# An attention and feed-forward pass: contexts assembled by transfers, and the parts of queries and keys made by GpSimd

## What was changed

**Contexts.** ScalarE copies the bank whole: the even group's at n % 8 == 4 into `ctx_raw`, the odd group's at n % 8 == 0 (next pair's first step) into a new tile `ctx_odd`. SP brings the rows together in SBUF by 12 transfers of 16 partitions each per pair: 4 for the even denominators (n % 8 == 5), then, at n % 8 == 1, 4 for the odd denominators and 4 for the odd contexts. The three VectorE instructions and the masks go. The last context product of a turn is made within step 0 of the next turn.

**Queries and keys.** For the blocks made in the turns, ScalarE writes the single-precision sum into `qk_sum` and frees the bank; GpSimd converts it to the high part and subtracts for the low part; SP's fills wait for GpSimd.

**Order.** The inversion's two halves are set between and after the exponentials of steps 2, 10, 20 and 26; the transposes "x" come first in steps 13 to 16 (before: last in 12 to 15), and ScalarE's and VectorE's work on them is first too. Statistics of the input rows go to steps 0 and 2 (before 1 and 2), moments are split over two steps, output rows are normalised in steps 20 to 23, the rounding jobs have other steps. In the last turn the feed-forward's weights are loaded in 4 + 4 + 4 pieces in steps 15 to 26, and VectorE's 12 conversions are three per step in steps 28 to 31.

```diff
-    MAGIC_AT, SUM_AT, BIG_AT, ROUND_AT, STORE_AT = (
-        (2, 7, 12, 22, 27), (3, 8, 13, 23, 28), (4, 9, 14, 24, 29), (5, 11, 15, 25, 30), (6, 12, 16, 26, 31))
+        (6, 10, 14, 20, 26), (7, 11, 15, 23, 29), (8, 12, 16, 24, 30), (9, 13, 18, 25, 31), (10, 14, 19, 26, 31))
...
+        def denominators_even(k):
+            slot = k % O % 2
+            sp.wait_ge(c0_out, k + 1)
+            if k > 1:
+                sp.wait_ge(c_l, k - 1)
+            for j in range(GH):
+                lo = 2 * D * j
+                sp.dma_start(den[lo:lo + D, slot, :], ctx_raw[lo + D:lo + 2 * D, slot, :]).then_inc(den_even, 16)
+
+        def contexts_together(k):
+            slot = k % O % 2
+            sp.wait_ge(c1_out, k + 1)
+            for j in range(GH):
+                lo = 2 * D * j
+                sp.dma_start(den[lo + D:lo + 2 * D, slot, :], ctx_odd[lo:lo + D, :]).then_inc(den_odd, 16)
+            sp.wait_ge(den_even, (k + 1) * GH * 16)
+            for j in range(GH):
+                lo = 2 * D * j
+                sp.dma_start(ctx_raw[lo + D:lo + 2 * D, slot, :], ctx_odd[lo + D:lo + 2 * D, :]).then_inc(ctx_in, 16)
...
                         fill(b + later, g)
+                if n % 8 == 5:
+                    denominators_even(b * O + n // 8)
+                if n % 8 == 1 and b * O + n // 8:
+                    contexts_together(b * O + n // 8 - 1)
                 if n % T == 1:
...
+                if last and 15 <= n < 15 + 2 * KC:
+                    name, c = ("gate", "up")[(n - 15) // KC], (n - 15) % KC
+                    rows, dst = ((gate_d, ffn.gate_q), (up_d, ffn.up_q))[(n - 15) // KC]
+                    sp.dma_start(dst[:, c, :], rows[c * P:c * P + P, :]).then_inc(ffn.w_in[name], 16)
+                if last and 23 <= n < 23 + DOWN_PARTS:
...
+        def parts(n, item):
+            number, part = qk_number(n, item), 2 * "qk".index(item[0])
+            pool.wait_ge(side_free, side_at[item, n] + 1)
+            refilled(pool, n, item[1])
+            pool.tensor_copy(qkT[:, part, :], qk_sum[:]).then_inc(qk_high, 1)
+            pool.wait_ge(qk_high, number + 1)
+            pool.tensor_tensor(qkT[:, part + 1, :], qk_sum[:], qkT[:, part, :], ALU.subtract).then_inc(qk_l, 1)
...
+            if in_turn(n, item):
+                if qk_number(n, item) > 0:
+                    act.wait_ge(qk_l, qk_number(n, item))
+                act.activation(qk_sum[:], bank[:], ACT.Identity, bias=b_qk[:, part // 2, i:i + 1]).then_inc(side_free, 1)
+                return
...
-            act.mul(ctx_raw[:, o % 2, :], cps[:], half_mask[:, 0:1]).then_inc(c0_out, 1)
-            act.mul(den[:, o % 2, :], cps[:], half_mask[:, 1:2]).then_inc(c0_out, 1)
+            act.copy(ctx_raw[:, o % 2, :], cps[:]).then_inc(c0_out, 1)
+
+        def contexts_odd(k):
+            act.wait_ge(pv_done, PV0 + (2 * k + 2) * T)
+            if k > 0:
+                act.wait_ge(ctx_in, k * GH * 16)
+                act.wait_ge(den_odd, k * GH * 16)
+            act.copy(ctx_odd[:], cps[:]).then_inc(c1_out, 1)
...
-            act.wait_ge(den_sh, k + 1)
+            act.wait_ge(den_even, (k + 1) * GH * 16)
+            act.wait_ge(den_odd, (k + 1) * GH * 16)
...
-                if n in (10, 20, 26):
-                    o = (10, 20, 26).index(n)
-                    invert(b * O + o, o)
+                inverted = {2: b * O - 1, 10: b * O, 20: b * O + 1, 26: b * O + 2}.get(n, -1)
+                refined = {3: b * O - 1, 11: b * O, 21: b * O + 1, 28 if last else 27: b * O + 2}.get(n, -1)
...
+                    if j == 1 and inverted >= 0:
+                        invert(inverted, inverted % O)
+                    if j == 1 and refined >= 0:
+                        refine(refined, refined % O)
+                    if j == 3 and inverted >= 0:
+                        invert_back(inverted)
+                if n % 8 == 0 and b * O + n // 8:
+                    contexts_odd(b * O + n // 8 - 1)
...
-            dve.scalar_tensor_tensor(den[:, o % 2, :], cps[:], half_mask[:, 0:1], den[:, o % 2, :], ALU.mult, ALU.add).then_inc(c1_out, 1)
...
-            dve.scalar_tensor_tensor(ctx_raw[:, o % 2, :], cps[:], half_mask[:, 1:2], ctx_raw[:, o % 2, :], ALU.mult, ALU.add).then_inc(c1_out, 1)
...
-            dve.stream_shuffle(den[:, o % 2, :], den[:, o % 2, :], [(i + D) % 32 for i in range(32)]).then_inc(den_sh, 1)
...
+                if items and items[0][0][0] == "x":
+                    rot_item(items[0][1], items[0][0])
+                    items = items[1:]
...
-                    if u == 0 and n:
-                        contexts(b, n - 1)
+                    if u == 0 and b * STEPS + n:
+                        contexts(*divmod(b * STEPS + n - 1, STEPS))
...
-            contexts(b, STEPS - 1)
```

More of the change, by code:

```diff
@@ L43, with aggregate, sums @@
 AGGR = 7
-def aggregate(dve, n, T, width, stats, mean, spread, varpe, stat_done, step_done, half=0.5):
+def aggregate(dve, *args):
+    sums(dve, *args)
+    spreads(dve, *args)
+def sums(dve, n, T, width, stats, mean, spread, varpe, stat_done, step_done, half=0.5):
     dve.wait_ge(stat_done, n * T + T)
@@ L52, in aggregate, with spreads @@
     dve.tensor_tensor(spread[:, 2, :], stats[:, :, 2], stats[:, :, 5], ALU.add).then_inc(step_done, 1)
+def spreads(dve, n, T, width, stats, mean, spread, varpe, stat_done, step_done, half=0.5):
     dve.wait_ge(step_done, n * AGGR + 2)
@@ L176, in attention_pass @@
     ctx_raw = keep("ctx_raw", [P, 2, S])
+    ctx_odd = keep("ctx_odd_groups", [P, S])
     den = keep("denominators", [P, 2, S])
@@ L273, in rot_step @@
         if XT0 <= n < XT0 + T and b < B - 1:
-            out.append((("x", n - XT0), b + 1))
+            out.insert(0, (("x", n - XT0), b + 1))
         if n >= STEPS - T and b == B - 1:
@@ L324, in of_next, with in_turn, qk_number, refilled @@
         return 1 if n >= NEXT else 0
+    FIRST_QK = 4
+    def in_turn(n, item):
+        return n > 0 or item not in ahead
+    def qk_number(n, item):
+        return (n * O + item[1]) * 2 + "qk".index(item[0]) - FIRST_QK
     def filled(n, g):
         return (n * (G // SETS) + g // SETS + 1) * FILL
+    def refilled(engine, n, i):
+        for g in (2 * i - 2, 2 * i - 1):
+            if g >= 0:
+                engine.wait_ge(stack_in[g % SETS], filled(n, g))
+            elif n > 0:
+                engine.wait_ge(stack_in[g % SETS], filled(n - 1, g + G))
     def slots(g):
@@ L364, in attention_pass @@
     XS = 1024.0
+    DOWN_PARTS = 4
     shared = Shared()
@@ L787, in stats, with moments @@
             dve.bn_stats(norms[name]["stats"][:, t, :], rows[:, t, :]).then_inc(ln_stat[name], 1)
-        def moments(name, n):
+        def moments(name, n, parts=(sums, spreads)):
             a = norms[name]
-            aggregate(dve, n, T, H, a["stats"], a["mean"], a["spread"], a["varpe"], ln_stat[name], ln_step[name], -0.5)
+            for part in parts:
+                part(dve, n, T, H, a["stats"], a["mean"], a["spread"], a["varpe"], ln_stat[name], ln_step[name], -0.5)
         def normalise(name, rows, done, n, t):
@@ L932, in turn @@
                     first_rows()
-                if last and n == 24:
-                    dve.wait_ge(ffn.w_in["down"], 16)
-                    for f in range(ffn.F):
-                        dve.tensor_copy(ffn.down_q[:, f, :], ffn.down_in[:, f, :]).then_inc(ffn.down_ready, 1)
                 if last and n == 27:
@@ L941, in turn @@
                                           ffn.norms["in"]["rstd"][:, t:t + 1], ALU.subtract, ALU.mult).then_inc(ffn.xn_ready, 1)
-                for k, (item, of) in enumerate(items):
+                k = -1
+                for item, of in items:
                     reduce_maxima(of, item)
-                    if k == 0 and before:
+                    if item[0] == "x":
+                        continue
+                    k += 1
+                    if k == 0 and before and before[0][0] in "vo":
                         take(before[1], before[0])
@@ L948, in turn @@
                         stats("out", y, before[0][1])
-                    if n in (1, 2) and k in (1, 2) and not last:
-                        t = 2 * (n - 1) + k - 1
+                    if n in (0, 2) and k in (1, 2) and not last:
+                        t = n + k - 1
                         if t == 0:
@@ L953, in turn @@
                         stats("in", x_rows, t)
-                    if n == 3 and k == 1 and not last:
-                        moments("in", b + 1)
-                    if n == 18 and k == 1 and b:
-                        moments("out", b - 1)
-                    if n % 8 == 0 and n and k == 1:
-                        denominators_odd(b, n // 8 - 1)
-                    if n % 8 == 0 and n and k == 2:
-                        contexts_odd(b, n // 8 - 1)
-                    if n % 8 == 1 and n > 1 and k == 0:
-                        shuffle(n // 8 - 1)
+                    if n in (3, 4) and k == 1 and not last:
```

(8 more changed lines are left out.)

89 lines of the change are left out of this document (42 added, 47 removed).

## The program it belongs to

```
xn = layernorm(x);  q, k, v = heads(xn Wq + bq), heads(xn Wk + bk), heads(xn Wv + bv)
x = x + layernorm(heads_joined(softmax(q k^T / 4) v) Wo + bo)
xn = layernorm(x);  f = silu((xn fp8(gate_w)) gate_s) * ((xn fp8(up_w)) up_s)     (512 -> 1536)
x = x + layernorm((f fp8(down_w)) down_s)                                        (1536 -> 512)
```

## Baseline

| | us |
|---|---|
| runs of the kernel | 1712.39, 1712.83, 1716.59 (median 1712.83) |
| the profiled execution | 1714.72, span 1712.9, granted clock 0.977 |
| busy in the span | PE 1585.2, DVE 1191.8, ACT 908.0, POOL 619.7 |
| moved by DMA | 105.63 MB, 62 GB/s in the mean |

### Profiler output for the unedited kernel

The page is one execution under the profiler, slowest core; times in us unless marked ns, Lnnn a source line. Parts: engine busy times, 40 slices in busy tenths (PEclk is TensorE's granted clock), DMA queues, the critical chain, the costliest instruction groups (busy, mean ns, idle before and its releaser), DMA issues.

```text
span 1712.9 us, 22893 instructions
## 1 busy us (share of the span) xinstructions
PE 1585.2 (93%) x8266; PEld 728.8 (43%) x8266; DVE 1191.8 (70%) x2200; ACT 908.0 (53%) x1624; POOL 619.7 (36%) x504
## 2 busy tenths in 40 slices
PE   4899999999999999999999999879999999999996
PEld 3433333333334334333333433215555555555553
DVE  6698898898888888888888888764254353353433
ACT  3177676666766767767767766672222222222221
POOL 4124343533633542542443352143332232232331
PEclk9799999999999999999999999979999999999998
DMA  3412212312211312321221121510201201201110
GB/s 115 102 37 72 52 45 71 88 50 65 79 56 50 97 35 60 91 55 51 84 73 49 46 81 41 164 56 19 87 25 50 74 25 49 75 25 50 50 50 25
DMA packets 81740, 105.63 MB, mean 62 GB/s; under 512 B 16214, under 2 KB 46934, under 8 KB 81624
## 3 DMA queue, kind: packets, MB, share of 16 engines
q1 hardware_dynamic: 81628, 104.17, 20.8%
HBM read 52.71 MB, written 21.50 MB: 43 GB/s over the span
## 4 chain that ended last, share of the span: by engine, by line
PE 61%; DVE 24%; ACT 8%; issue 5%; DMA 1%; POOL 1%; SPq 1%; POOLq 0%; ACTq 0%; DVEq 0%
PE ring L1371 19%; PE side L1001 13%; DVE maxima L832 11%; PE down_sums L1385 10%; PE contexts L1076 8%; PE scores L1063 6%; PE maxima_scores L1040 4%; ACT probs L741 3%; DVE channel_shift_bits L971 2%; DVE channel_shift_bits L969 1%; DVE denominators L857 1%; DVE qkT L816 1%; DVE stats_in L787 1%; DVE y L823 1%; DVE ctx_raw L862 1%
## 5 line engine op out<-in xcount | busy, mean ns | idle before, releaser
L832 DVE TENSOR_REDUCE maxima<-maxima_scores 128x1 f32<-128x512 f32 x1024 | 655.5, 679 | 92.7 <-PE maxima_scores L1040 87.4
L741 ACT ACTIVATE probs<-scores 128x512 f32<-128x512 f32 x1024 | 549.4, 601 | 283.8 <-PE scores L1063 283.1
L1040 PE MATMUL maxima_scores<-k_stack,q_stack 64*128 64x512 f16 x1024 | 340.2, 390 | 47.2 <-DVE maxima L832 46.7
L1063 PE MATMUL scores<-q_stack,k_stack 64*128 64x512 f16 x1024 | 326.8, 390 | 14.2 <-ACT probs L741 8.1
L1076 PE MATMUL contexts<-probs,v_around_ones 128*32 128x512 f32 x2048 | 278.7, 616 | 8.4 <-ACT denominators L685 3.5
L1321 DVE SCALAR_TENSOR_TENSOR fuse<-ring,up_scale,gate 128x512 f32<-128x512 f32 x96 | 72.0, 750 | 292.9 <-PE ring L1371 284.2
L1235 POOL TENSOR_TENSOR fuse_low<-fuse,fuse_high 128x512 fp32r<-128x512 f32 x96 | 137.8, 1436 | 372.7 <-ACT fuse_high L1257 372.7
L1257 ACT CAST fuse_high<-fuse 128x512 fp32r<-128x512 f32 x96 | 59.4, 619 | 291.9 <-PE down_sums L1385 270.0
L1063 PEld LDWEIGHTS scores<-q_stack,k_stack 64*128 64x128 f16 x1024 | 65.5, 94 | 339.6 <-ACT probs L741 183.2
L1385 PE MATMUL down_sums<-down_q,fuse_high 128*128 128x512 f32 x384 | 168.0, 437 | 1.1 <-issue 0.8
L1371 PE MATMUL ring<-xT_high_ffn,gate_q 128*128 128x512 f16 x384 | 146.6, 382 | 7.4 <-DVE xT_low_ffn L1294 5.9
(11 more groups left out here) (201 smaller groups left out, 2409.4 us busy)
## 6 DMA issues: line engine op xcount, KB each, us to landing
q_stack<-qkT SPq DMA_DIRECT2D x192, 64.0 KB, 2.0
k_stack<-qkT SPq DMA_DIRECT2D x192, 64.0 KB, 2.0
x_rows<-in_L_attn_hidden_states SPq DMA_DIRECT2D x8, 1024.0 KB, 5.3
x_residual<-in_L_attn_hidden_states SPq DMA_DIRECT2D x32, 256.0 KB, 2.9
middle_rows<-y SPq DMA_DIRECT2D x32, 256.0 KB, 3.3
x_rows_ffn<-middle_rows SPq DMA_DIRECT2D x8, 1024.0 KB, 5.6
x_residual_ffn<-middle_rows SPq DMA_DIRECT2D x8, 1024.0 KB, 7.9
out_rows<-y_ffn SPq DMA_DIRECT2D x32, 256.0 KB, 2.2
```

The costliest lines, as they stand in the source:

```text
L741: act.activation(probs[:, n % 2, j, :], work[(b * (GH * STEPS) + GH * n + j) % RING][:], ACT.Exp, scale=float(D) ** -0.5).then_inc(p_full, 1)
L832: dve.tensor_reduce(maxima[:, g % 2, at:at + 1], bank[:], AX.X, ALU.max).then_inc(rot_free, 1)
L1040: mm = pe.matmul(bank[:], q_st[half, s, qc * P:qc * P + P], k_st[half, s, :], start=True, stop=True)
L1063: mm = pe.matmul(work[i % RING][:], k_st[half, s, c * P:c * P + P], q_st[half, s, :], start=True, stop=True)
```

## Measured

Run time went down by 5.4%.

The changed kernel takes 1620.04 us (median of three runs, 1620.01 to 1622.83) against 1712.83: a ratio of 0.946, 95% interval 0.943 to 0.948. The forecast was 1625, the range 1590 to 1668. The profiled execution has a span of 1618.1, 94.8 less than before.

The account below looks back on a forecast made before the run. Turns bound by TensorE with VectorE just behind; 19.3 us per middle turn to be had. Middle turns -67, turn 0 -9, last turn -16, hand-over +4: -88 us, so 1625 against the median; range 1590 to 1668.

Parts of the forecast that it names:

- The turn's start: Start of a middle turn: moving the last context product and the inversion gains 4.5 us of 19.3, half clock included.
- VectorE's load: Per turn VectorE loses 14.9 us of instructions, from 118.6 to 104, under the 117.4 of undisturbed steps.
- GpSimd, 1.04 and 1.27: Query and key blocks: GpSimd's added conversion and subtraction bounded by 1.04 and 1.27 us, one of each taken.
- ScalarE's crowding, 2.0: Steps 13 and 21: four ScalarE pieces before the exponentials cost 1.0 us each, 2.0 per turn.
- VectorE's leftovers, 2.0: Steps 9, 15 and 17: output-row blocks still meet transposes or turning of maxima, 2.0 us per turn, between 0 and 4.
- The inversion's room: Inversion waiting for four denominator transfers: 5.1 us against a place at 5.9, room 0.8, costed at nothing.
- Turn 0 and the last turn: Turn 0 gains 9 us; the last turn 16, of which up to 5 stays out if scale loads hold SP.
- GpSimd holds VectorE: Rival, chance 0.10: a third more GpSimd work makes VectorE wait and TensorE pays 16 to 19 us: 1643.
- Late rows: Rival, chance 0.12: GpSimd late by a job, TensorE waits 1.5 us more per pair, 5.5 a turn, 44 in all: 1669.
- Nothing much to get: Rival, chance 0.04: TensorE's busy 128.7 of 136.7 us a turn is true work, returns eat the remaining 8: 1712.
- Slower: Rival, chance 0.06: parts, denominators and rows over 2.8 us late at all 32 pairs, clock falls too: 1743.
- Almost the floor: Rival, chance 0.06: only the transposes come back in a turn, 119.6 us each: 1585.

Follow-up runs that it names:

- both put back: Changed kernel with the old making of query and key parts and of contexts restored, the changed instruction order kept: 1655.50 us.
- the contexts alone put back: Changed kernel with contexts and denominators again put together by VectorE with two masks and a shuffle, without transfers: 1642.88 us.
- queries and keys put back: Changed kernel with the high part of queries and keys again made by ScalarE and the low part by VectorE: 1629.78 us.

## Review

### Why the prediction was right, and where it was not

The total came out 5 us below the forecast; the parts were less well sized than that. The six middle turns gave 13 us more than forecast, turn 0 and the last turn 6 less, and the hand-over cost 0.6 more. That half of the first miss is cancelled by the others is luck. The prediction put nearly all of a middle turn's gain down to named waits, which was right, but it did not part the order's share from VectorE's load, and the order alone gave half.

- **The turn's start, 4.5 us.** 3.6 came, with the clock back at 1.00 as named. Less was there than the 4.5: the first window of the earlier trace rows starts at the product at the turn's end, and what it takes in more is missing from the turn's last window; cut by exponentials, steps 0 and 1 took 11.0 us where 7.3 is undisturbed, so 3.7 was to be had. The gain was put down to the product issued inside the next step and the inversion one step later; the product's place alone is worth 0.8 us a turn (1.0 with the old work in place). Three things share it.
- **VectorE's load, 14.9 us a turn.** It fell by 13.1, to 105.5 (predicted 104). "The steps of 6.10 and 5.04 us then lose their cause" was right, for two different reasons. The step of 6.10 (step 4) is the order's: with the load of before, steps 4 and 5 already fall from 10.1 to 8.2, and to 7.4 with the work moved. The step of 5.04 (step 10) is the load's: 4.65 with both put back and with the contexts alone put back, 3.97 with the contexts moved.
- **GpSimd, 1.04 and 1.27.** Measured 0.63 and 1.16: the conversion, which reads one tile, is well below the row it was taken from, even below that row's quarter to the low side (0.78). So the parts come 0.5 us sooner than counted. The late rows of maxima cost 0.1 us a turn (step 0) instead of 1.9; that the sooner parts are the reason is argued from the thin room, not tried. GpSimd has 71.4 us a turn instead of the 77 that were forecast. That the place is thin was right: 1.3 us later costs 30 us.
- **ScalarE's crowding, 2.0.** Of steps 21 and 22 together 0.6 us is left over 7.3; step 13 is among the transposes, whose 2.2 turned out as 3.2.
- **VectorE's leftovers, 2.0.** 1.7 by the steps 2 to 11 and 17 to 20.
- **The inversion's room, costed at nothing.** Step 26 is 4.5 to 5.5 us, and the shorter step 28 (2.9) returns part of it; 0.6 a turn stays over steps 26 to 31. What took the room was not the copy or the landing but two sends of rows ahead of the fill on SP, which the prediction did not count although the kernel has them on that queue. With them moved, 0.2 stays over these steps.
- **A middle turn.** Predicted 125.5, measured 123.4; six of them 79.9 us shorter, not 67. Most of the miss is the late rows and ScalarE.
- **Turn 0 and the last turn.** 7.4 of 9, and 11.2 of 16. The reservation ("if they still hold SP, up to 5 of this stays out") is what happened at step 20: a wait of 4.48 for the rows of maxima, the sign that the prediction had named as a wrong one ("over 2 us at a pair"), at one pair of 32. The denominators' wait at step 26 was not foreseen, nor that a landing there takes 4.2 us and not 2.0. With the loads elsewhere the turn is 107.6, 22.8 below that of before.
- **The hand-over, 4 us dearer.** 4.6, and the first gate 3.1 later by the links that were named; with VectorE in their place 3.4 come back.

The rivals: *GpSimd holds VectorE* had its wait but not its price. VectorE's four-element instruction L65 takes 1.26 us beside GpSimd's L614, to whose end it lasts, and 0.16 elsewhere. The new parts are not its cause: its mean is 0.99 us with queries and keys put back, too. L1040 takes 0.61 in the mean (before 0.83). The Trainium skill (SBUF — State Buffer, section Who interferes with whom) has one engine fully blocked for the other's instruction; these rows agree. TensorE does not pay: 8.2 us more of GpSimd's work a turn change no step's median by more than 0.13 us. *Late rows* stands behind a margin of less than 1.3 us; its own sum is off a little, since four times 1.5 is 6.0 a turn, not 5.5. *Nothing much to get* took TensorE's busy time for true work; that time itself fell, from 128.7 to 122.4 us a turn. *Slower* would have needed 2.8 us at each pair. *Almost the floor* (119.6 a turn) is not reached even with step 26 mended, which gives 123.0.

### What to carry to other kernels

When work is moved off an engine, test the new order with the old work put back before the gain is credited to the move: here order gave half of each middle turn's gain with the engine's load unchanged, and a part of what the move gave came from a copy that another engine lost. A queue that issues transfers in order passes every lateness on: look at what stands ahead of the transfer that someone waits for (a store that waits for a job, scale loads, sends of rows) before the transfer itself. An engine with room can be loaded further at no cost, if what others wait for is not behind the new work.

### What the runs showed of the hardware

- GpSimd's conversion of one single-precision tile of 128x512 to half precision takes 0.63 us, where groups of operations on two tiles take 1.16 to 1.43 in the mean and one on the same tile twice 1.04.
- A transfer of 16 partitions within SBUF takes SP 0.62 us to issue and lands in 2.0 (median), so eight hold its queue for 5 us. Four of them that shared the DMA engines with loads of weights, at a DMA share of 0.99, landed in 4.2.
- TensorE's clock was granted at 0.53 and 0.61 (near 1.2 GHz) for the 8 us around the wait of 4.48 in the last turn, while in the middle turns, where TensorE's matmuls never wait for over 0.3 us, it is 1.00 in the mean of each. The windows:

```profile
1010.00:1014.00 4.00, 1.69 (x8) 0.33 (x12) 1.01 (x2) 0.99 (x3) 0.00 (x0) 0.53 0.47 133
1014.00:1018.00 4.00, 3.18 (x16) 0.51 (x9) 2.46 (x5) 2.83 (x7) 0.53 (x1) 0.61 0.74 278
```
